# A routed feed-forward, a recurrence and attention on one core: one list schedule for all engines, and the state's decay as a product on GpSimd

**Profiler page.** How to read it: one execution, slowest core, us unless ns; L and a number is a source line. 1 busy time by engine, 2 the same in 40 slices (tenths; PEclk the granted TensorE clock), 3 DMA queues, 4 the chain that set the end, 5 groups by cost and what they waited for, 6 DMA issues and landing times.

```text
span 501.9 us, 13113 instructions
## 1 busy us (share of the span) xinstructions
PE 456.3 (91%) x4434; PEld 319.2 (64%) x4434; DVE 323.5 (64%) x1300; ACT 257.6 (51%) x881; POOL 31.1 (6%) x108
## 2 busy tenths in 40 slices
PE   3899997898999999989989989999979998999994
PEld 2677776566786776856677656666545554555652
DVE  5756787876777778665875657875568637116631
ACT  3542643643646445446333574456671468774562
POOL 7120200110200101001000010000000000000000
PEclk9999997998999999988976999999988999999998
DMA  8500000000000000000000000000010001001001
GB/s 309 205 1 2 2 1 1 1 2 3 0 3 2 1 1 3 1 1 2 2 2 1 2 1 2 2 2 4 2 21 3 4 1 24 3 3 23 3 3 23
DMA packets 7984, 8.39 MB, mean 17 GB/s; under 512 B 5616, under 2 KB 6896, under 8 KB 7792
## 3 DMA queue, kind: packets, MB, share of 16 engines
q1 hardware_dynamic: 7488, 7.29, 4.5%
q10 hardware_dynamic: 432, 0.27, 0.2%
HBM read 6.44 MB, written 1.05 MB: 15 GB/s over the span
## 4 chain that ended last, share of the span: by engine, by line
PE 75%; ACT 10%; DVE 7%; issue 5%; DMA 2%; ACTq 0%; SPq 0%; DVEq 0%
PE ybk L947 17%; PE hid L1092 12%; PE cbk L1110 12%; PE ybk L1068 6%; PE hid L1044 3%; PE hid L933 3%; PE hid L997 2%; DVE wm L1318 2%; ACT hb L789 2%; PE hid L1049 2%; PE hid L1000 2%; PE hid L972 2%; DVE vbk L1406 2%; PE cbk L1044 1%; PE hid L1024 1%
## 5 line engine op out<-in xcount | busy, mean ns | idle before, releaser
L1110 PEld LDWEIGHTS cbk<-hs,rec 128*128 128x128 f32 x512 | 82.5, 200 | 70.5 <-ACT hs L872 61.2
L1110 PE MATMUL cbk<-hs,rec 128*128 128x8 f32 x512 | 94.6, 257 | 22.3 <-ACT hs L872 18.6
L1092 PE MATMUL hid<-xsp,up 128*128 128x256 f16 x672 | 99.7, 292 | 2.9 <-DVE lg L1219 1.1
L947 PE MATMUL ybk<-hg,down 128*128 128x256 f32 x352 | 98.8, 405 | 1.2 <-DVE hg L1275 1.2
L861 ACT ACTIVATE d<-cbk 128x8 f32<-128x8 f32 x256 | 45.7, 178 | 105.5 <-PE cbk L1110 104.8
L1406 DVE TENSOR_TENSOR_SCAN vbk<-d 128x16 f32<-128x16 f32 x256 | 50.9, 199 | 55.1 <-ACT d L861 50.0
L1092 PEld LDWEIGHTS hid<-xsp,up 128*128 128x128 f16 x672 | 68.2, 112 | 15.1 <-ACT hb L789 2.0
L1395 DVE SCALAR_TENSOR_TENSOR d<-hs,leak,d 128x8 f32<-128x8 f32 x256 | 57.6, 225 | 24.8 <-ACT hs L872 22.9
L872 ACT ACTIVATE hs<-vbk 128x8 f32<-128x8 f32 x256 | 45.0, 176 | 53.6 <-DVE vbk L1406 52.3
L947 PEld LDWEIGHTS ybk<-hg,down 128*128 128x128 f32 x352 | 61.6, 195 | 7.9 <-DVE hg L1275 1.9
L1280 DVE TENSOR_TENSOR hg<-hb,hid 128x256 f32<-128x256 f32 (+1 forms) x104 | 50.0, 481 | 12.7 <-PE hid L933 12.1
(11 more groups left out here) (198 smaller groups left out, 589.5 us busy)
## 6 DMA issues: line engine op xcount, KB each, us to landing
qz<-up_in SPq DMA_DIRECT2D x3, 512.0 KB, 7.2
kp<-maskr_in SPq DMA_DIRECT2D x1, 1024.0 KB, 11.3
out_dram<-silu SPq DMA_DIRECT2D x4, 256.0 KB, 2.9
x<-x_in SPq DMA_DIRECT2D x7, 128.0 KB, 8.1
down<-down_in SPq DMA_DIRECT2D x1, 768.0 KB, 9.0
att<-att_in SPq DMA_DIRECT2D x1, 751.0 KB, 9.3
down<-down_in SPq DMA_DIRECT2D x1, 640.0 KB, 6.6
qz<-rows SPq DMA_DIRECT2D x32, 2.0 KB, 1.7
```

The costliest lines, as they stand in the source:

```text
L947: m = pe.matmul(ybk[l][:, 0:n], D(l, "w2" if shared else "e2", e * f + i), hg[:, hg_of[made] % NHG, i * n:i * n + n], start=first and i == ...
L1092: m = pe.matmul(into, up[:, pw, a:a + P], x_part(c, l, px, slice(0, n)), start=j == 0, stop=j == 2)
L1110: pe.matmul(pre, wh, hs[:, t, :], start=False, stop=True, skip_group_check=True).then_inc(gate_pre, 1)
```

**Timings so far.**

| | us |
|---|---|
| median of 3 runs | 504.9 |
| lowest and highest | 499.32, 507.87 |
| the profiled execution's own time | 503.72 |
| its span, first to last instruction | 501.9 |
| TensorE busy | 456.3 |
| VectorE busy | 323.5 |
| ScalarE busy | 257.6 |
| GpSimd busy | 31.1 |

**Reference program.**

```python
x = x + moe0(x, cond)   # shared silu(x@w1)*(x@w3)@w2 and 8 gelu experts, top 2 of 8 by router gates
x = x + moe1(x, cond)   # the same with 2 shared experts

def step(h, z_t):       # the recurrence: 256 steps, h is [8, 128]
    gate = sigmoid(h @ Wh.T + z_t @ Wz.T + b)
    h_new = tanh(h * (1 - alpha) + gate * z_t)
    return h_new, h_new
x = x + scan(step, cond, x)

q, k, v = split(x @ c_attn_w + c_attn_b)     # 16 heads of 8, causal, one more key and value from cond
k, v = concat([k_img, k]), concat([v_img, v])
x = x + softmax(q @ k.T / sqrt(8) + mask) @ v @ c_proj_w + c_proj_b
```

**Modification.** The slots are gone. `schedule` holds a queue for each engine and family of units, the five instructions of each recurrence step among them (`DECAY` on GpSimd, `STEP` on TensorE, `GATE` on ScalarE, `SCAN` on VectorE, `NEW` on ScalarE), and takes again and again the one that can start first by a table of durations. Whenever a step's instruction is placed, `foresee` notes when each engine will next be wanted by the chain; `fits` lets another unit go ahead only if it ends by then within a slack, or, if it is longer than a window, directly behind a step's instruction. Units with several instructions are now placed in parts. The decay becomes one product `h * leak` on GpSimd, and the scan runs over three elements a batch: tanh by 0, z/2 by (tanh), `h * leak` by 1. The ring of prepared inputs has 64 steps, not 128, and each holds z/2 in two places. The diff, cut to its core:

```diff
-ZR = 128
+ZR = 64
...
-CAPS = {"before": (1100, 1100, 1100), "in": (1200, 1200, 1200), "behind": (1800, 2100, 2000)}
 ACT_LAST = ("E", "S", "K", "Q", "GT")
-LATE = ("E", "S", "K", "Q")
+ENGINES = ("pe", "act", "dve", "pool")
+SLACK = {"pe": .1, "act": .05, "dve": .05, "pool": .1}
+WINDOW = {"pe": .88, "act": .45, "dve": .88, "pool": .88}
...
+def schedule(units):
+
+    chain = [(kind, t) for t in range(T) for kind in ("DECAY", "STEP", "GATE", "SCAN", "NEW")]
+    needs, banked, number, queues = {}, set(), {}, {}
+    for n, (key, bank, need) in enumerate(units):
...
+    for key in chain:
+        kind, t = key
+        c = chunk_of(t)
+        before_t = [(("NEW", t - 1), "act")] if t else []
+        number[key] = -1
+        needs[key] = [(k, of, next(iter(costs(key)))) for k, of in {
+            "DECAY": before_t, "STEP": [(("C", c), "pe")] + before_t, "GATE": [(("STEP", t), "pe")],
+            "SCAN": [(("GATE", t), "act"), (("DECAY", t), "pool"), (("Z", c), "act")], "NEW": [(("SCAN", t), "dve")]}[kind]]
...
+    def fits(key, eng, at, cost):
+
+        if number[key] < 0 or at >= soon[eng] or at + cost <= soon[eng] + SLACK[eng]:
+            return True
+        k, done = last[eng]
+        return cost > WINDOW[eng] and k in ("STEP", "NEW", "SCAN") and at <= done + .15
+
+    def foresee(key, at):
+
+        kind, t = key
+        gate = at + .43 if kind == "STEP" else at
+        scan = gate + .23 if kind in ("STEP", "GATE") else at
+        new = scan + .25 if kind != "NEW" else at
+        ready = new + .24
+        c = chunk_of(t + 1) if t + 1 < T else None
+        ready = 1e9 if c is None or (("C", c), "pe") not in end else max(ready, end[("C", c), "pe"])
+        if kind == "STEP":
+            soon["act"] = gate
+        if kind in ("STEP", "GATE"):
+            soon["dve"] = scan
+        if kind in ("GATE", "SCAN"):
+            soon["act"] = new
+        if kind != "DECAY":
+            soon["pool"] = new + .23
+        if kind == "NEW":
+            soon["act"] = ready + .43
+        if kind in ("SCAN", "NEW"):
+            soon["dve"] = ready + .66
+        soon["pe"] = ready
...
     while queues:
         found = []
         for (eng, family), queue in queues.items():
-            t = start(queue[0], eng)
-            if t is not None:
-                found.append((t, eng, number[queue[0]], family))
-        assert found, {q: v[0] for q, v in queues.items()}
+            key, part = queue[0]
+            at = start(key, part, eng)
+            if at is not None and fits(key, eng, at, costs(key)[eng][part]):
+                found.append((at, eng, number[key], family))
+        assert found, (soon, {q: v[0] for q, v in queues.items()})
         t0, eng = min(f[:2] for f in found)
-        t, _, _, family = min((f for f in found if f[1] == eng and f[0] <= t0 + EAGER), key=lambda f: f[2])
-        k = queues[eng, family].pop(0)
+        at, _, _, family = min((f for f in found if f[1] == eng and f[0] <= t0 + EAGER), key=lambda f: f[2:3] + f[:1])
+        key, part = queues[eng, family].pop(0)
...
+        free[eng] = at + parts[part]
+        lists[eng].append((key, part if len(parts) > 1 else None))
...
+        if number[key] < 0:
+            if kind != "DECAY":
+                last[eng] = kind, free[eng]
+                foresee(key, at)
...
 def plan():
...
-    s = step = 0
-    while left or step < T:
-        if step < T:
-            c = chunk_of(step)
-            if ("C", c) in slot_of and slot_of["C", c] < s and ("Z", c) in slot_of and slot_of["Z", c] + 1 < s:
-                step_slot[step] = s
-                step += 1
...
-            if any(cost and used[eng][s + lat[eng]] and used[eng][s + lat[eng]] + cost > caps[eng]
-                   for eng, cost in (("pe", up), ("act", ua), ("dve", ud))):
-                continue
...
+    return schedule(units)
...
-        d0 = sb("d0", [P, ZR, B, 2])
-        d1 = sb("d1", [P, 2, B, 2])
+        dd = sb("dd", [P, ZR, 2, B, 3])
...
-        vps = vbk[:, 0:2 * B]
+        vps = vbk[:, 0:3 * B]
...
+            nc.gpsimd.memset(dd[:, :, 0, :, 0], 0.0)
+            nc.gpsimd.memset(dd[:, :, 0, :, 2], 1.0).then_inc(pool_set, 1)
...
+                if kind == "DECAY":
+
+                    t, = key
+                    if t:
+                        pool.wait_ge(h_full, t)
+                    else:
+                        pool.wait_ge(in_rec, 32)
+                        pool.wait_ge(consts, 1)
+                    tts(dd[:, t % ZR, 1, :, 2], hs[:, t, :], leak[:, 0:1].broadcast_to([P, B]), ALU.mult).then_inc(decay, 1)
...
-                    nc.scalar.activation(d0[:, z0:z0 + CHUNKS[c], :, 1], x[:, cols(c)].rearrange("p (t b) -> p t b", b=B),
-                                         ACT.Copy, scale=0.5).then_inc(act_done, 1)
+                    z = x[:, cols(c)].rearrange("p (t o b) -> p t o b", o=1, b=B).broadcast_to([P, CHUNKS[c], 2, B])
+                    nc.scalar.activation(dd[:, z0:z0 + CHUNKS[c], :, :, 1], z, ACT.Copy, scale=0.5).then_inc(act_done, 1)
...
+            for key, _ in lists["pe"]:
+                if key[0] == "STEP":
...
                     if t:
                         pe.wait_ge(h_full, t)
...
+                else:
                     unit(key)
...
+            for key, part in lists["dve"]:
+                if key[0] == "SCAN":
+                    t = key[1]
+                    dve.wait_ge(gate_th, t + 1)
+                    dve.wait_ge(decay, t + 1)
+                    dve.wait_ge(act_done, nth["act", ("Z", chunk_of(t))])
+                    nc.vector.tensor_tensor_scan(vps, dd[:, t % ZR, 0].rearrange("p b o -> p (b o)"),
+                                                 dd[:, t % ZR, 1].rearrange("p b o -> p (b o)"), 0.0, ALU.mult,
+                                                 ALU.add).then_inc(blend, 1)
...
-                stt(d1[:, t % 2, :, 1], hs[:, t, :], leak[:], d0[:, t % ZR, :, 1], ALU.mult, ALU.add).then_inc(decay, 1)
-
-                first = [k for i, k in enumerate(units) if i < len(units) // 2]
-                rest = units[len(units) // 2:]
-                cut = len(units) % 2 == 1 and rest[0][0] in HALVED
-                for key in first:
-                    unit(key, None)
-                if cut:
-                    unit(rest[0], 0)
-                dve.wait_ge(gate_th, t + 1)
-                dve.wait_ge(decay, t + 1)
-                nc.vector.tensor_tensor_scan(vps, d0[:, t % ZR].rearrange("p b o -> p (b o)"),
-                                             d1[:, t % 2].rearrange("p b o -> p (b o)"), 0.0, ALU.mult,
-                                             ALU.add).then_inc(blend, 1)
```

More of the change, by code:

```diff
@@ L106, in costs @@
[L106 to L134, removed]
+    k, c = key[0], key[1] if len(key) > 1 else 0
@@ new lines, in costs @@
+    if k == "W":
+        a, b = PIECES[key[2]][1:]
+        return {"act": (.18 + (b - a) * .00085,), "dve": (.16 + (b - a) * .00104,)}
+    if k == "Y":
+        n = CHUNKS[c] * B
+        return {"pe": (.0017 * n * min(512 // n, SHARED[key[2]] if key[3] == "s" else E),)}
+    if k == "A":
+        return {"pe": ((.67, .48, .32, .43)[c],), "dve": (.69 if c != 2 else .55,)}
+    if k == "S":
+        return {"pe": (.43 if key[4] == c // 2 else .22,), "act": (.69,)}
+    if k == "QZ" and key[2] in QZ_ACT[c] and key[3]:
+        return {"act": (.75, .75)}
@@ new lines, in landed, with bank, start @@
+def landed(key):
+    if key[0] == "W":
+        return (7.2, 7.7, 9.0, 10.0)[key[2]]
+    if key[0] == "Y" and key[1] == 0:
+        return (9.0, 14.0)[key[2]]
+    return {"XS": 15.0, "IK": 25.0, "MB": 25.0}.get(key[0], 7.0)
+def schedule(units):
+    chain = [(kind, t) for t in range(T) for kind in ("DECAY", "STEP", "GATE", "SCAN", "NEW")]
+    needs, banked, number, queues = {}, set(), {}, {}
+    for n, (key, bank, need) in enumerate(units):
+        needs[key], number[key] = need, n
+        if bank:
+            banked.add(key)
+    for key in chain:
[6 more added lines that the diff above has]
+            "SCAN": [(("GATE", t), "act"), (("DECAY", t), "pool"), (("Z", c), "act")], "NEW": [(("SCAN", t), "dve")]}[kind]]
+    for key in chain + [u[0] for u in units]:
+        family = (key[:3] if key[0] in ("R", "SA", "SB", "E", "M", "GT") else key if key[0] == "Y" else
+                  key[0] if key[0] in ("STEP", "GATE", "SCAN", "NEW", "DECAY") else "P" if key[0] in ("KP", "QP") else key[:2])
+        for eng, parts in costs(key).items():
+            for i in range(len(parts)):
+                queues.setdefault((eng, family), []).append((key, i))
+    end = {(("XS", 0), "pool"): 7.0, (("XS", 1), "pool"): 11.3}
+    free = {"pe": 5.0, "act": 7.0, "dve": 8.0, "pool": 13.5}
+    last = {eng: (None, 0.0) for eng in ENGINES}
+    soon = dict.fromkeys(ENGINES, 1e9)
+    users = [None] * (NHT + TAIL)
+    lists, nth, bank_of, before = {eng: [] for eng in ENGINES}, {}, {}, {}
+    hb_users, hg_users, sa_users, s_users, av_done = [], [], [], [], [0]
```

(155 more changed lines are left out.)

418 lines of the change are left out of this document (175 added, 243 removed).

**After the run.** Slower: a run takes 2.9% more time than it did.

The changed kernel took 518.64 us (median of 10 runs, 514.87 to 520.45) against 504.62 us for the kernel before (10 runs): a ratio of 1.0293, 95% interval 1.0249 to 1.0338. It is slower by about 14 us. Medians are over all runs; ratios leave out runs over 1.5% slower than the fastest of the same kernel. The profiled execution took 516.63 us, its span 514.8 us, 12.9 us more than the span before, at a mean granted clock of 0.933 against 0.952.

What follows compares the result with a forecast made beforehand. The prediction took TensorE to bound the kernel almost everywhere (456.3 of 501.9 us busy). From 504.9 us it took 14 us of idle time and 3 us of clock, giving 488 us, range 474 to 507.

Steps and rivals of the forecast that it cites:

- a way to 518 us: Rival: starts forecast some 0.1 us off, 256 steps wait more, half reaching TensorE, about 13 us; slower by over 2%: 0.12.
- TensorE bounds this kernel almost everywhere: Whole kernel: TensorE busy 456.3 of 501.9 us, against 323.5 on VectorE and 257.6 on ScalarE.
- About half of the 28.5 us of idle time in and behind the recurrence goes, 14 us: TensorE during or just behind the recurrence: forecasting states and placing only fitting work before them removes 14 of 28.5 us idle.
- The sum: Whole kernel: 504.9 us less 14 of TensorE idle time and 3 of granted clock gives 488 us.
- With fewer gaps some clock comes back, 3 us: TensorE's granted clock, low in the stretches with most idle time, partly recovers with fewer gaps, counted as 3 us.
- the two stretches that were named: 75 to 100 us and 250 to 300 us: most idle time (4.5 and 5.2 us), granted clock 0.86 and 0.80.
- The decay's move counts for nothing: Decay, VectorE to GpSimd: 57.6 us off VectorE, 256 products of about 0.23 us on GpSimd, nothing counted directly.
- the longer scan hide in the chain: Recurrence step: the slightly longer scan is in the chain but should hide; no time counted.

**Why the prediction was wrong.**

It said 488 us, faster; the kernel took 518.6 us. The range, 474 to 507 us, did not hold it. The main cause is TensorE's clock: near the end of the recurrence it fell to 1.2 GHz, for 7 us and then, behind steps with little work on TensorE, for 27 us. Holding it up with idle products, products whose result nobody reads, gave back 10 to 12 of the 14 us lost.

The prediction also named a way to 518 us: the schedule's forecasts are off by 0.1 us, every step makes an engine wait longer, and half of that reaches TensorE. The number came out by luck. TensorE's idle time did not grow, and that before the step's own product fell from 22.3 to 18.1 us.

**"TensorE bounds this kernel almost everywhere": right by its listed busy time,** with 45.6 of 514.8 us idle. It does not hold in thin steps, those at the chain's own pace with little other work in them: there the serial chain sets the pace.

**"About half of the 28.5 us of idle time in and behind the recurrence goes, 14 us": wrong.** TensorE's idle time was 45.6 us before and after. From 20 us to the last step's product it fell from 26.0 to 23.5 us; in the first 20 us and behind the recurrence it grew by as much. The steps themselves did get faster at first. VectorE was already waiting for the gate in 213 of 256 steps (109 before), and ScalarE for the scan in 242 (171 before), and the median step took 1.12 us (1.22 before). But the mean from the first state to the last fell only from 1.288 to 1.274 us, as the last 31 steps ran mostly at half clock. Each step also carried less other work: 2372 products are done ahead of the last step's, 2567 before. The recurrence ended 3.2 us earlier and what follows it took 16.1 us longer. With the clock held up by idle products the two were 11.9 us earlier and 13.1 us longer, so even then, in the profiled executions, the trade gained nothing. The sum took idle time as a quantity that a better order removes; this order moved work from beside the recurrence to behind it.

The sum also took busy time for full time. In the thin steps from 338 to 345 us TensorE is listed as busy for 6.16 of 7 us, yet a product of 256 columns more in each of them left the step at 1.12 us. The Trainium skill, "Trainium Kernel Development and Optimization", section Performance Expectations, says that matmul busy time is a bad metric for how close a kernel is to the hardware's limit, because matmuls are pipelined. The trace of these steps agrees.

**"With fewer gaps some clock comes back, 3 us": wrong in sign, and this is the main cause of the result.** The clock did rise in the two stretches that were named, 0.80 to 0.92 and 0.86 to 0.93. But near the end of the recurrence, where the kernel before ran at full clock from 320 to 372 us, TensorE was at 1.2 GHz for 7 us from 330 us on. Then came steps of 1.11 us with a single unit of the attention's maxima in most of them, and behind these 27 us at 1.2 GHz. The last 31 steps took 1.55 us each, against 1.40 before. With one idle product of 256 columns in each of the last 56 steps the clock stayed at full there, the last 31 steps took 1.19 us each, 11.3 us less in all (2.9 us in the short stretch, 8.4 us in the long one), and the kernel 506.5 us, with work added. The same product with 8 columns kept nothing: 519.0 us. The clock's fall at the end of the recurrence is thus worth 12 of the 14 us by the medians, about 10 by the ratios to the kernel before. The mean clocks give the same size: counted as if TensorE had always had work, (0.067 x 514.8) - (0.048 x 501.9) = 10 us more are lost than before, an estimate.

That it was the thin steps that let the clock fall is read from the traces: they stand just ahead of the 27 us. The idle products stood in the full steps too, so the runs don't show which of them held it. No gap in the thin steps was long: the largest idle time TensorE shows there, from 338 to 347 us, is 0.26 us. The Trainium skill, "TensorE: Matmul & The Clock Gate", section What's actually happening, has it that the default state is throttled and activity releases the throttle. The pair of added products, 256 columns against 8, agrees. In the same page of the Trainium skill, section A second HAM failure mode: psum-queue depth-cycling, short idle times between groups of products make the clock go up and down. The fall behind steps with idle times of at most 0.26 us agrees. Listed busy time did not show this loss: the long stretch at half clock is listed as 99% busy.

**"The decay's move counts for nothing": nearly.** GpSimd's product (217 ns) is done some 0.4 us before the scan needs it. But with the decay alone changed, in the old order, the kernel was 0.8% slower (0.3 to 1.25%). With the decay alone put back, in the new order, it took 513.3 us, 5 us less than with both changes, but the intervals of the two ratios overlap. The prediction had the longer scan hide in the chain. It takes 219 ns for 24 elements against 199 ns for 16, the state's tanh starts 250 ns after the scan's start, not 234, and steps at the chain's pace went from 1.10 to 1.12 us. 0.02 x 256 = 5 us would be the most that this can cost (an estimate). That it is the cause is not shown: in the profiled execution with the decay alone changed the mean step was 1.288 us, as before. ScalarE's wider copy of z/2 (8 times 0.45 us more) and GpSimd's gate units, now dealt out between the decays, changed with it and were not tried apart. The 57.6 us taken from VectorE gained nothing, as forecast.

**What is left.** With idle products on both sides the new order and the new decay are still slower than before, by 0.8% by the medians and 1.5% by the ratios (give or take 0.9%). Part of that may be the decay's, whose new form cost 0.8% in the old order. Letting each step take slightly more work (a slack of 0.2 us in place of 0.1 in the rule that holds units back) brought the kernel with idle products from 506.5 to 501.5 us; the runs don't tell whether by the order or by the clock. An order that avoids thin steps without idle products was not tried.

**What to carry to other kernels.**

A schedule that makes a serial chain faster by keeping other work out of its way pays only if the work kept out costs less later than the chain gains. Here, with the clock held up, the chain ended 11.9 us earlier and the rest took 13.1 us longer. So compare what is left when the chain ends, not the chain's pace. Where TensorE bounds, look for stretches whose steps run at the chain's floor with little beside it, even if the page calls TensorE 90% busy, and look at the granted clock behind them. To test whether the clock is the loss, add a product nobody reads, once with many columns and once with few.

**What the runs showed of the hardware that was not expected.**

- The clock stayed at half for 27 us (and, with an idle product of 8 columns a step, from about 345 to 385 us) while TensorE was listed as over 98% busy. The last 31 steps took 48.2 us with this stretch and 36.9 us at full clock, with 31 products more in them.
- A product of 256 columns in each of the last 56 steps took 10 to 12 us off a kernel of 518 us, and left thin steps at 1.12 us.
- With a stretch of 17 us at half clock removed from the kernel before by idle products, the clock was lower later in the profiled execution (0.83 at 350 to 360 us, 1.00 without them), and the time did not change clearly (502.3 against 504.3 us).
- Taking 225 ns a step from VectorE made the kernel no faster. 8 more elements in the scan cost 20 ns a step where steps ran at the chain's pace (1.10 to 1.12 us), and did not show in the mean step of 1.288 us.
